# Vision tower on one core: one load queue in order of use, two weight depths built on GpSimd, GELU table loaded ahead, last feed-forward product in other banks

### What does this kernel compute?

```python
# x (4, 512, 256, 4)
h = einsum('bhid,oi,od->bho', x, weighted_sum, weight)     # token mixing
h = h + attn(layernorm(h))       # linear attention and GELU mlp, both after an rmsnorm
h = h + ffn(layernorm(h))        # real(ifft(fft(x) @ w)) + bias

def attn(x):                     # (4, 512, 256), 16 heads
    q, k, v = split(rmsnorm(x, scale1) @ qkv_w.T); q, k = exp(-q*q/2), exp(-k*k/2)
    kv = einsum('bhnd,bhne->bhde', k, v); z = 1 / (q . k.sum + 1e-6)
    x = x + gamma * (proj(q kv z) + proj_b)
    return x + gamma * (gelu(rmsnorm(x, scale2) @ conv1_w.T + conv1_b) @ conv2_w.T + conv2_b)
```

### What was edited?

All first loads go out on the sync queue, in the order in which they are used, and none on ScalarE's queue; the second weight depth is loaded apart from the other two. GpSimd builds the weight depths 2 and 3, which VectorE built. In token mixing of sample 0 the low part of the weights is multiplied before the low part of x. The warm-up has 10 matmuls in place of 14. A one-column GELU on ScalarE stands ahead of `normalize2(1)`; `qz_split(3)`, `square_sum2(2)` and `normalize2(2)` take other places among the GELUs. `ffn` of the last sample writes to banks 6, 6, 7 and 2 in place of 4 and 5, its last pair signals each tile, and its last two tiles are stored one by one. `stats3` is cut in `moments3`, by pair, and a short rest, and those of samples 2 and 3 stand earlier on VectorE. The last bias of samples 2 and 3 is added by GpSimd, by pair; `nt(3, 0)` and `nt(3, 1)` stand ahead of `ffn(2, 0)` and `ffn(2, 1)`.

```diff
-WARM_UP = 14
+LAST_PAIR = (B - 1, PAIRS - 1)
+LAST_FFN_BANKS = (6, 6, 7, 2)
+WARM_UP = 10
...
+        def ffn_out(b, t):
+
+            bank = FFN_BANKS[t // PAIR]
+            if b == B - 1:
+                bank = LAST_FFN_BANKS[t]
+            return ps[:, bank, (t % PAIR) * C:(t % PAIR + 1) * C]
...
-            for i in range(CH):
-                sp.dma_start(x_ring[:, 0, i * T:(i + 1) * T], x[0, 0, :, i * T:(i + 1) * T]).then_inc(
-                    first_x_in if i == 0 else x_in[0], 16)
-            sp.dma_start(w_bc[:, 1:D, :].rearrange("p d o -> p (d o)"), w[:, C:D * C]).then_inc(w_rest_in, 16)
-            for d in range(1, D):
+            sp.dma_start(ws_sb[:, 0:C], ws[:, 0:C]).then_inc(ws_in, 16)
+            sp.dma_start(w_bc[:, 0, :], w[:, 0:C]).then_inc(w_in, 16)
+            sp.dma_start(x_ring[:, 0, 0:T], x[0, 0, :, 0:T]).then_inc(first_x_in, 16)
+            sp.dma_start(ws_sb[:, C:CH * C], ws[:, C:CH * C]).then_inc(ws_rest_in, 16)
+            sp.dma_start(x_ring[:, 0, T:CH * T], x[0, 0, :, T:CH * T]).then_inc(x_in[0], 16)
+            sp.dma_start(w_bc[:, 1, :], w[:, C:2 * C]).then_inc(w_second_in, 16)
+            load_x(0, 1)
+            sp.dma_start(w_bc[:, 2:D, :].rearrange("p d o -> p (d o)"), w[:, 2 * C:D * C]).then_inc(w_rest_in, 16)
+            for d in range(2, D):
                 load_x(0, d)
             sp.dma_start(vecs[:], vec).then_inc(vec_in, 16)
...
+                    if (b, p) != LAST_PAIR:
+                        sp.wait_ge(out_ready, TT * b + PAIR * (p + 1))
+                        sp.dma_start(out[b, :, PAIR * p * C:PAIR * (p + 1) * C], pair(h, b, p)).then_inc(out_sent, 16)
+            for t in range(TT - PAIR, TT):
+                sp.wait_ge(out_ready, TT * (B - 1) + t + 1)
+                sp.dma_start(out[B - 1, :, t * C:(t + 1) * C], h[:, B - 1, t, :]).then_inc(out_sent, 16)
+            sp.wait_ge(out_sent, 16 * (PAIRS * B + 1))
...
-                    pe.wait_ge(first_xlo_ready, unit)
-                    for t in range(TT):
-                        nc.tensor.matmul(ps[:, t, 0:C], xlo_ring[:, d, rows[t]], wtok_hi[:, d, wc],
-                                         start=False, stop=False)
                     if d == 0:
                         pe.wait_ge(first_wlo_ready, i + 1)
                     else:
                         pe.wait_ge(wtok_lo_ready, d)
                     for t in range(TT):
-                        mm = nc.tensor.matmul(ps[:, t, 0:C], xhi_ring[:, d, rows[t]], wtok_lo[:, d, wc],
+                        nc.tensor.matmul(ps[:, t, 0:C], xhi_ring[:, d, rows[t]], wtok_lo[:, d, wc],
+                                         start=False, stop=False)
+                    pe.wait_ge(first_xlo_ready, unit)
+                    for t in range(TT):
+                        mm = nc.tensor.matmul(ps[:, t, 0:C], xlo_ring[:, d, rows[t]], wtok_hi[:, d, wc],
                                               start=False, stop=(unit == CH * D))
...
+                elif b == B - 1:
+                    pe.wait_ge(gelu_ready, HT * B)
+                    pe.wait_ge(h1_ready, PAIRS * B)
                 else:
                     pe.wait_ge(out_ready, TT * (b - 1) + PAIR * (p + 1))
                 for t in range(PAIR * p, PAIR * (p + 1)):
                     for c in range(CH):
                         rows = slice(t * P, (t + 1) * P)
-                        mm = split_mm(tile_out(FFN_BANKS, t), xn_hi[:, b, c, rows], xn_lo[:, b, c, rows],
+                        mm = split_mm(ffn_out(b, t), xn_hi[:, b, c, rows], xn_lo[:, b, c, rows],
                                       m_hi[:, c, :], m_lo[:, c, :], c == 0, c == CH - 1)
-                mm.then_inc(ffn_done, 1)
+                    if (b, p) == LAST_PAIR or t % PAIR == PAIR - 1:
+                        mm.then_inc(ffn_done, 1)
...
+            nt(3, 0)
             ffn(2, 0)
-            nt(3, 0)
+            nt(3, 1)
             ffn(2, 1)
-            nt(3, 1)
             ffn(3, 0)
             ffn(3, 1)
...
+            def gelu_table():
+
+                nc.scalar.activation(table_in[:], warm[:, 0:1], ACT.Gelu)
+
+            def gelu_values(b, j):
                 act.wait_ge(c1_done, HT * b + j + 1)
                 if b >= 1:
                     act.wait_ge(gelo_ready, HT * (b - 1) + j + 1)
                 nc.scalar.activation(g[:, j, :], ps[:, CONV1_BANKS[(HT * b + j) % 2], :], ACT.Gelu,
                                      bias=vecs[:, V_CONV1B + j:V_CONV1B + j + 1]).then_inc(gelu_ready, 1)
+
+            def gelu_hi(b, j):
                 act.wait_ge(gelu_ready, HT * b + j + 1)
                 if b >= 2:
                     act.wait_ge(c2_done, PAIRS * (b - 1))
                 copy(ghi[:, b % 2, j, :], g[:, j, :], gehi_ready)
...
-            act.dma_start(ws_sb[:, 0:C], ws[:, 0:C]).then_inc(ws_in, 16)
-            act.dma_start(w_bc[:, 0:1, :].rearrange("p d o -> p (d o)"), w[:, 0:C]).then_inc(w_in, 16)
-            act.dma_start(ws_sb[:, C:CH * C], ws[:, C:CH * C]).then_inc(ws_rest_in, 16)
+            first_wtok_split(0)
             first_x_split(0, 0)
-            first_wtok_split(0)
+            first_wtok_split(1)
...
             square_sum2(1)
+            gelu_table()
             normalize2(1)
             gelu(0, 0)
             g_split(3)
             gelu(0, 1)
             xn2_split(1)
             gelu(0, 2)
+            gelu_values(0, 3)
+            qz_split(3)
+            gelu_hi(0, 3)
+            gelu(1, 0)
             square_sum2(2)
-            gelu(0, 3)
-            qz_split(3)
+            gelu(1, 1)
             normalize2(2)
-            gelu(1, 0)
-            gelu(1, 1)
             gelu(1, 2)
...
+            def late_ffn_bias(b, p):
+
+                pool.wait_ge(bias_ready, 2)
+                pool.wait_ge(nt_done, PAIRS * b + p + 1)
+                pool.wait_ge(bn3_ready, TT * b + PAIR * (p + 1))
+                tiles = h[:, b, PAIR * p:PAIR * (p + 1), :]
+                nc.gpsimd.tensor_tensor(tiles, tiles, chan_sb[:, BC_FFN:BC_FFN + 1, :].to_broadcast([P, PAIR, C]),
+                                        ALU.add).then_inc(late_hf_ready, 1)
+
             def r3_pow(b):
                 pool.wait_ge(st3_ready, b + 1)
                 nc.gpsimd.tensor_tensor(r3[:, b], st3[:], minus_half[:, 0:TT], ALU.pow).then_inc(r3_ready, 1)
 
+            def wtok_build(d):
+
+                if d == PAIR:
+                    pool.wait_ge(ws_in, 16)
+                    pool.wait_ge(ws_rest_in, 16)
+                    pool.wait_ge(w_rest_in, 16)
+                nc.gpsimd.tensor_tensor(wtok[:, d, :].rearrange("p (c o) -> p c o", c=CH),
+                                        ws_sb[:].rearrange("p (c o) -> p c o", c=CH),
+                                        w_bc[:, d:d + 1, :].to_broadcast([P, CH, C]), ALU.mult).then_inc(late_wtok_ready, 1)
+
             constants()
+            wtok_build(2)
+            wtok_build(3)
...
-            for b in range(B):
+            for b in range(B - 1):
                 r3_pow(b)
+            late_ffn_bias(2, 0)
+            late_ffn_bias(2, 1)
+            late_ffn_bias(3, 0)
+            r3_pow(B - 1)
+            late_ffn_bias(3, 1)
...
-            def wtok_build(d):
-
-                if d == 1:
-                    dve.wait_ge(w_rest_in, 16)
-                nc.vector.tensor_tensor(wtok[:, d, :].rearrange("p (c o) -> p c o", c=CH),
+            def second_wtok_build():
+
+                dve.wait_ge(w_second_in, 16)
+                nc.vector.tensor_tensor(wtok[:, 1, :].rearrange("p (c o) -> p c o", c=CH),
                                         ws_sb[:].rearrange("p (c o) -> p c o", c=CH),
-                                        w_bc[:, d:d + 1, :].to_broadcast([P, CH, C]), ALU.mult).then_inc(wtok_ready, 1)
+                                        w_bc[:, 1:2, :].to_broadcast([P, CH, C]), ALU.mult).then_inc(second_wtok_ready, 1)
...
             def result(b, p):
 
-                dve.wait_ge(hf_ready, b + 1)
+                if b < PAIR:
+                    dve.wait_ge(hf_ready, b + 1)
+                else:
+                    dve.wait_ge(late_hf_ready, PAIRS * (b - PAIR) + p + 1)
                 dve.wait_ge(r3_ready, b + 1)
-                dve.wait_ge(ffn_done, PAIRS * b + p + 1)
                 for t in range(PAIR * p, PAIR * (p + 1)):
+                    if (b, p) == LAST_PAIR:
+                        dve.wait_ge(ffn_done, PAIRS * b + t)
+                    else:
+                        dve.wait_ge(ffn_done, PAIRS * b + p + 1)
                     nc.vector.scalar_tensor_tensor(
-                        out=h[:, b, t, :], in0=ps[:, FFN_BANKS[p], (t % PAIR) * C:(t % PAIR + 1) * C],
-                        scalar=r3[:, b, t:t + 1], in1=h[:, b, t, :], op0=ALU.mult, op1=ALU.add).then_inc(out_ready, 1)
+                        out=h[:, b, t, :], in0=ffn_out(b, t), scalar=r3[:, b, t:t + 1], in1=h[:, b, t, :], op0=ALU.mult, op1=ALU.add).then_inc(out_ready, 1)
...
             first_wtok_build(0)
```

(85 more changed lines are left out.)

### What does the profiler show before the change?

One profiled execution on the slowest core, in us unless ns is written; L12 is line 12 of the kernel. 1 busy time (PEld: TensorE's weight loads), 2 busy tenths in 40 slices (PEclk: granted clock), 3 DMA queues, 4 the chain that ended last, 5 costly groups with the idle time before them and its releaser, 6 DMA issues.

```text
span 198.3 us, 3501 instructions
## 1 busy us (share of the span) xinstructions
PE 186.7 (94%) x1356; PEld 175.0 (88%) x1356; DVE 142.8 (72%) x283; ACT 114.3 (58%) x224; POOL 24.2 (12%) x28
## 2 busy tenths in 40 slices
PE   7789999999999999999999999989999999999960
PEld 7679999999999898999999999858889999999850
DVE  0668947698745555966945969769966985985993
ACT  2367669695523895571676577998677425422100
POOL 3000050503401200000001002020020200200321
PEclk9999999999999999999999999999999999999997
DMA  4956899964000000000000000000000002002032
GB/s 121 404 163 212 231 346 347 358 231 141 0 0 3 0 0 0 3 0 0 0 3 0 0 2 3 2 0 3 0 0 3 0 0 88 21 0 106 0 111 106
DMA packets 5344, 14.91 MB, mean 75 GB/s; under 512 B 720, under 2 KB 1104, under 8 KB 5328
## 3 DMA queue, kind: packets, MB, share of 16 engines
q1 hardware_dynamic: 4896, 14.29, 20.2%
q10 hardware_dynamic: 432, 0.39, 0.9%
HBM read 12.59 MB, written 2.10 MB: 74 GB/s over the span
## 4 chain that ended last, share of the span: by engine, by line
PE 76%; ACT 8%; DVE 5%; issue 4%; DMA 3%; POOL 1%; POOLq 1%; ACTq 0%; DVEq 0%
PE ps L256 16%; PE ps L258 15%; PE ps L257 15%; PE ps L309 5%; PE ps L388 4%; PE ps L390 4%; PE ps L392 4%; PE ps L414 4%; DMA ws_sb<-ws 3%; PE ps L352 2%; PE ps L280 2%; ACT xn_hi L618 2%; PE ps L276 2%; PE ps L287 2%; PE ps L453 1%
## 5 line engine op out<-in xcount | busy, mean ns | idle before, releaser
L618 ACT ACTIVATE xhi_ring<-x_ring 128x512 fp32r<-128x512 f32 (+1 forms) x36 | 27.1, 769 | 6.2 <-DMA x_ring<-x 5.7
L256 PE MATMUL ps<-wtok_hi,xhi_ring 128*128 128x256 f32 x96 | 27.6, 287 | 0.0
L257 PE MATMUL ps<-wtok_hi,xlo_ring 128*128 128x256 f32 x96 | 27.2, 283 | 0.0
L258 PE MATMUL ps<-wtok_lo,xhi_ring 128*128 128x256 f32 x96 | 27.1, 283 | 0.0
L618 ACT ACTIVATE xn_hi<-ps 128x512 fp32r<-128x512 f32 x24 | 13.1, 594 | 15.1 <-PE ps L309 15.1
L751 ACT ACTIVATE x_ring<-ps,vecs 128x512 f32<-128x512 f32 x16 | 10.9, 684 | 15.5 <-PE ps L258 15.5
L257 PEld LDWEIGHTS ps<-wtok_hi,xlo_ring 128*128 128x128 f32 x96 | 18.4, 192 | 0.0
L258 PEld LDWEIGHTS ps<-wtok_lo,xhi_ring 128*128 128x128 f32 x96 | 18.4, 192 | 0.0
L256 PEld LDWEIGHTS ps<-wtok_hi,xhi_ring 128*128 128x128 f32 x96 | 18.4, 192 | 0.0
L1162 DVE TENSOR_TENSOR xlo_ring<-x_ring,xhi_ring 128x512 fp32r<-128x512 f32 x16 | 11.0, 688 | 10.0 <-ACT xhi_ring L618 9.9
L256 PE MATMUL ps<-c_hi,xhi_ring 128*128 128x256 f32 x64 | 18.0, 281 | 0.0
(11 more groups left out here) (140 smaller groups left out, 537.3 us busy)
## 6 DMA issues: line engine op xcount, KB each, us to landing
x_ring<-x SPq DMA_DIRECT2D x15, 512.0 KB, 5.3
out<-h SPq DMA_DIRECT2D x8, 256.0 KB, 2.1
wtok<-conv_w SPq DMA_DIRECT2D x2, 512.0 KB, 4.0
wtok<-qkv_w SPq DMA_DIRECT2D x1, 768.0 KB, 6.8
x_ring<-x SPq DMA_DIRECT2D x2, 256.0 KB, 4.5
k<-freq SPq DMA_DIRECT2D x1, 512.0 KB, 9.1
x_ring<-chan SPq DMA_DIRECT2D x1, 512.0 KB, 4.0
v<-w SPq DMA_DIRECT2D x1, 384.0 KB, 5.8
```

What stands on the lines that cost most here:

```text
L256: nc.tensor.matmul(bank_ap, w_hi, m_hi_, start=first, stop=False)
L257: nc.tensor.matmul(bank_ap, w_lo, m_hi_, start=False, stop=False)
L258: return nc.tensor.matmul(bank_ap, w_hi, m_lo_, start=False, stop=last)
L618: nc.scalar.activation(dst, src, ACT.Copy).then_inc(done, 1)
```

### How fast was the old version?

| what | before |
|---|---|
| median of 3 runs | 199.96 us (199.55 to 200.65) |
| the profiled execution's own time | 200.0 us |
| its span | 198.3 us |
| granted TensorE clock, mean | 0.994 |
| PE busy | 186.7 us (94%) |
| DVE busy | 142.8 us (72%) |
| ACT busy | 114.3 us (58%) |
| POOL busy | 24.2 us (12%) |
| first matmul on data | 7.41 us |
| ScalarE's table load for GELU | starts at 123.53 us, 1.28 us |
| longest waits of PE (waits view) | 1.2 us before the first data, 0.9 for `xn_lo` of DVE (L1187), 0.8 for the GELU output of ACT (L751), 0.6 for `xhi_ring` of ACT, 0.4 for `wtok_lo` of DVE (L1128) |

### What was expected?

TensorE was taken to bound the kernel from the first product on data to about 188 us. Head 2.4 + middle 1.2 + tail 4.2 = 7.8 us, from 199.96 to 192.2 us, range 190.2 to 194.5 us.

### Did it help?

The kernel now needs 3.7% less time.

The changed kernel took 192.57 us (median of 4 runs, 191.76 to 192.97) beside 199.8 us for the kernel before: ratio 0.9629 with a 95% interval of 0.9607 to 0.9651, 7.2 us faster. The profiled execution took 192.79 us with a span of 191.1 us, also 7.2 us less than before. The forecast was 192.2 us.

The account below looks back on a forecast made before the run.

Parts of the forecast that it names:

- the tail: Behind the last matmul: statistics half a sample earlier and bias on GpSimd, plus TensorE's lost wait, forecast to give 4.2 us.
- the middle: The 25 us from 125 on: table load moved into a ScalarE wait and split moved forward, forecast to give 1.2 us.
- The head: From first data product to next stage: earlier start and about half of the stalls gone, forecast to give 2.4 us.
- 3.3 us closer: Tail: power ends before the last matmul, only the last tile's result (0.4 us) follows; last result 3.3 us closer.
- a wait of 0.9 us: Tail: TensorE was forecast to lose its wait of 0.9 us for the low split.
- reading TensorE's loss as its idle time: Middle: TensorE busy 23.59 of 25 us, so 1.4 us taken as lost to late GELU outputs and qz splits.
- The start near 6.0 us: Head: with the first weights ahead of x on one queue, first data product near 6.0 us instead of 7.41.
- About half of the stalls gone: Head: with two builds off VectorE, about half of TensorE's roughly 2.1 us of stalls were forecast to go.
- the 1.4 estimated: Head: a 128x512 weight build on GpSimd about 1.4 us, from two 128x256 operations in 1.43 us.
- The rival, GpSimd and VectorE slowing each other: Head and tail: 4 us operations hold TensorE about 3 us at depths 2 and 3, results 3 us; 201 us; slower 0.03.

### Why was the prediction right in its total, and where a term was off?

The main cause of the gain is the tail. With everything behind the mlp put back, and nothing else, the kernel took 197.12 us instead of 192.57: 4.6 us of 7.2. Putting back the middle (the order among the GELUs and the early table load) cost 2.4 us (194.95 us). The head (token mixing of sample 0) is worth 0.8 us by the two traces; no kernel had the whole of it put back. That the total came within 0.6 us of the forecast is in part luck: the head was forecast 1.6 us too high, the other two too low.

- **Tail, forecast 4.2 us, measured 4.5 in the traces and 4.6 in the timed runs: right.** The forecast said that the power for the last sample would end before the last matmul, that only the last tile's result would be left behind it (3.3 us closer), and that TensorE would lose a wait of 0.9 us. The power ran at 184.58 us for 1.02 and ended 2.4 us ahead of the last matmul (187.96); the last result came 3.2 us closer to it (4.02 to 0.80 us behind its start); TensorE gained 1.07 us. What carries it is VectorE's list: six results of 0.43 us stand end to end at the close. With only the last bias of two samples back on VectorE the kernel took 195.3 us, so the bias on GpSimd is 2.7 of the 4.6 us; the other 1.9 belong to the earlier statistics, the order of the turns, the banks and the stores, which were not parted.
- **The middle, forecast 1.2 us, measured 2.0: too small.** The step that failed is reading TensorE's loss as its idle time (25 less 23.59 us). In idle time the forecast came out: the same 25 us had 24.84 us busy after, 1.25 us more. But a matmul of 512 columns is drawn 0.40 us long and the next one starts 0.23 us after it when nothing holds it, so each wait is hidden for its first 0.17 us, and a short wait is hidden whole. Marks show it: from the turn of qz (128.82) to `attention(3)` (134.42) TensorE needed 5.60 us before and 3.64 after (128.11 to 131.75) for the same 20 matmuls, a difference of 1.96 us, of which the record has 0.79 and 0.43 as idle time. With the old order and the late table back, the stretch from `attention(2)` to the turn of sample 2 was 25.75 us again, beside 25.71 before and 23.72 changed. The forecast gave the early table load a part of this; with only that load left out, the kernel took 192.45 us, not more than the changed kernel's 192.57, so the order carries most of it and a gain of the load isn't shown.
- **The head, forecast 2.4 us, measured 0.76: this step was wrong.** The start near 6.0 us was right (6.04). "About half of the stalls gone" was not: with 11.5 us of products, TensorE stood 2.1 us between the start and the next stage before (21.00 - 7.41 - 11.5), and 2.7 after (20.24 - 6.04 - 11.5). One part waits for x of depth 1: ScalarE got it at 9.89 us, and TensorE stood for 1.5 us by its starts (8.70 to 10.66, less 0.48; 1.33 of them are recorded as idle). The other part is GpSimd. A build takes 1.7 us there (3.46 for two) and not the 1.4 estimated, 0.69 on VectorE; and a low split of VectorE beside it takes 1.57 us instead of 0.69. With the two builds back on VectorE and the one queue kept, TensorE did not wait once after the start of depth 1 (8.70 us for 8.64 us of work, 9.58 in the changed kernel), and the kernel took 191.93 us, 0.6 us less than the changed kernel, though the intervals overlap. So moving the builds, which was forecast as a gain, was a loss in the traces and no gain in the times. The figure 0.76 itself is loose: in four executions with the same head the next stage began between 19.31 and 20.51 us, which against the one trace before gives 0.5 to 1.7 us, all below the forecast.
- **The rival, GpSimd and VectorE slowing each other: it exists, at a small price.** It took 0.9 to 1.2 us in the head (9.55 to 9.87 us for 8.64 us of work in four kernels), not 3 us at each depth. In the tail GpSimd's biases took 1.29 us each and VectorE's operations beside them kept their 0.68 us.

The total was off by 0.6 us (7.8 forecast, 7.2 measured): 1.6 us too much in the head against 0.8 too little in the middle and, by the traces, 0.3 in the tail.

When do the two engines slow each other? In these traces it is when VectorE's operation has both inputs in SBUF: the low splits of the head, which read `wtok` and `wtok_hi` or `x_ring` and `xhi_ring`, took 1.57 and 1.84 us beside builds. The low splits, additions and results of the tail, which read one input from PSUM, were not slowed. It works the other way too: the power of GpSimd took 1.92 us where the addition of `h` and the bias (1.23 us, both in SBUF) had started on VectorE 0.17 us ahead of it, and 1.02 us once that addition had left VectorE. The Trainium skill, SBUF — State Buffer, section "Who interferes with whom", has the rule: "A DVE instruction with two SBUF inputs contends with a GpSimd instruction that reads SBUF". The traces here agree, in both directions, but not for every such pair: with the bias back on VectorE, the power had started 0.21 us ahead of an addition of two SBUF inputs, and neither was slowed (1.01 and 0.69 us). The power was slowed only where VectorE's operation had started first. The Trainium skill, GPSIMD Engine Reference, section "Elementwise — side-by-side cycle accounting", has GpSimd 1.96 times slower than VectorE for an addition of 2048 columns; here it is 1.29 to 0.68 us, 1.9 times, for the bias of 512 columns in the tail.

### What carries over to other kernels?

Behind the last matmul, what counts is the list of the engine that ends the kernel: take off it what another engine can do, and do ahead what doesn't need the last product. Price a wait of TensorE by the starts of matmuls at two fixed marks, since idle time in the record leaves out the drawn tail of each matmul. Before work moves from VectorE to GpSimd, look at what VectorE does meanwhile: operations with one input in PSUM were not slowed here, operations with both inputs in SBUF were, beside builds of 1.5 us and more.

### What did the runs show that was not expected?

The length of the warm-up and the loads' order seem to be tied. In the kernel with two load queues and 10 warm-up matmuls, 2.2 us of idle time were followed by sets of four matmuls 0.85 us apart for some 5.6 us, with a granted clock recorded as 1.00; the kernel before, with 14 warm-up matmuls and 1.2 us of idle time, started its first two sets 0.55 us apart (7.41 and 7.96 us) and soon ran them 0.48 us apart (9.28, 9.76, 10.24 us). Fewer warm-up matmuls may thus not have been free without the earlier start; no kernel had two load queues and 14 warm-up matmuls with the rest changed, so this isn't shown.

The landing of the first loads varies more than any other part: in four profiled executions with the same head, depth 1 started between 9.76 and 10.66 us and the next stage between 19.31 and 20.51 us. A difference of 1 us in the head needs more than one trace.
